# A graph network on one core: which earlier copy a count quad waits for in the dense sweeps

## The edit

The condition that moves the awaited quad one further on held for all quads 8 and 10 to 15 of a loop block, and now holds for quad 8 alone. Quad 8 still waits for the copy of quad 7, and quad 9 for the copy of the rows. Quads 10 to 15 wait for the copy of the quad two before them, where they waited for that of the quad just before. The first two blocks of a sweep ("static") and all else are as they were.

```diff
@@ count_quad, TensorE's stream @@
                     if not static and q == ROWS_AFTER + UNITS:
                         pe.wait_ge(rows_copied, k * (NT - 2) + s - 1)
                     elif q >= UNITS:
-                        quad_copied(pe, k, s, q - UNITS + (not static and q > ROWS_AFTER))
+                        quad_copied(pe, k, s, q - UNITS + (not static and q == ROWS_AFTER + 1))
                     elif not static or s:
                         quad_copied(pe, k, s - 1, QUADS - UNITS + q)
```

## The program it belongs to

```python
# 12500 nodes, 412500 edges (200000 pairs in both directions, and self loops)
def _aggregate(x, src, dst, num_nodes):
    return jax.ops.segment_sum(x[src], dst, num_segments=num_nodes)

def _L0_gnn_ref(x, edge_index):
    h = _aggregate(x, src, dst, num_nodes)      # sweep k = 0
    h = jax.nn.relu(h)
    h = _aggregate(h, src, dst, num_nodes)      # sweep k = 1
    return h

h = jnp.maximum(_layernorm(x, axis=-1), 0.0)
x = x + _L0_gnn_ref(h, edge_index)
h = jnp.maximum(_layernorm(x, axis=-1), 0.0)
x = x + _L1_gnn_ref(h, edge_index, edge_attr_64, ...)   # MLP over edges, mean per node, MLP
return x
```

## The kernel as it stood

| what | before |
|---|---|
| median of 3 runs | 6453.35 us (6452.27 to 6455.07) |
| profiled execution | 6455.88 us, span 6454.2 us |
| both dense sweeps, first to last start of L1112 | 384.3 to 3772.8 us |
| one loop block: `make_rows` to `make_rows` in the chain that ended last | 2016.75 to 2033.99 us |
| busy in 1000 to 2073 us (1073 us) | PE 877.32, DVE 648.31, ACT 704.22, POOL 593.97 us |
| granted TensorE clock in that stretch | 1.00 |
| DMA share in that stretch | 0.29 |

### Profiler output for the unedited kernel

One profiled execution on the slowest core, in us unless ns is written; L12 is line 12 of the kernel. 1 busy time (PEld: TensorE's weight loads), 2 busy tenths in 40 slices (PEclk: granted clock), 3 DMA queues, 4 the chain that ended last, 5 costly groups with the idle time before them and its releaser, 6 DMA issues.

```text
span 6454.2 us, 237478 instructions
## 1 busy us (share of the span) xinstructions
PE 4918.9 (76%) x84724; PEld 4406.3 (68%) x84725; DVE 4623.0 (72%) x9533; ACT 3304.3 (51%) x6033; POOL 3786.8 (59%) x3742
## 2 busy tenths in 40 slices
PE   0768888888886888888888876777777777777778
PEld 0757777777776777777777765666666666666668
DVE  6676666666665666666666658989889898898984
ACT  1056666666666666666666644333333333333333
POOL 3635555555554455555555527777777777777760
PEclk5889999999999999999999978999999999999996
DMA  3032232232233132232322113333333333333331
GB/s 103 15 67 53 52 62 53 52 62 53 52 64 66 36 63 52 57 59 52 59 56 53 31 48 77 85 83 86 81 82 85 82 83 82 82 85 82 84 75 29
DMA packets 573330, 416.71 MB, mean 65 GB/s; under 512 B 144518, under 2 KB 467241, under 8 KB 572112
## 3 DMA queue, kind: packets, MB, share of 16 engines
q1 hardware_dynamic: 466364, 300.00, 21.1%
q0 software_dynamic: 106384, 109.91, 7.6%
HBM read 260.43 MB, written 148.78 MB: 63 GB/s over the span
## 4 chain that ended last, share of the span: by engine, by line
PE 38%; DVE 23%; issue 17%; ACT 17%; DVEq 3%; DMA 1%; SPq 0%; ACTq 0%
PE psum L1139 13%; PE psum L1112 11%; ACT rows L885 9%; ACT x_rows L885 7%; DVE key_words L1746 5%; PE psum L1123 3%; DVE key_words L1737 3%; DVE key_words L1736 2%; PE psum L1250 2%; DVE key_words L1756 2%; DVE hit L1784 2%; PE psum L1238 2%; DVE rows L1686 1%; DVE x_rows L1686 1%; DVE key_words L1752 1%
## 5 line engine op out<-in xcount | busy, mean ns | idle before, releaser
L789 POOL DMA_INDIRECT ring<-table,staged x1688 | 1764.2, 1045 | 723.2 <-issue 628.0
L775 POOL DMA_INDIRECT cells<-arena,stage_words x768 | 885.2, 1153 | 857.7 <-ACT arena L890 618.5
L885 ACT CAST rows<-psum 128x784 bf16<-128x784 f32 x1372 | 1076.4, 815 | 485.7 <-PE psum L1112 483.8
L885 ACT CAST x_rows<-psum 128x784 bf16<-128x784 f32 x1372 | 1068.9, 816 | 479.0 <-PE psum L1112 478.9
L775 POOL DMA_INDIRECT cells<-edge_rows_b,stage_words x768 | 887.6, 1156 | 703.7 <-ACT edge_rows_b L890 498.9
L1677 DVE TENSOR_TENSOR arena<-number_twice,key_words 128x2048 bf16<-128x2048 int16 (+1 forms) x1176 | 1218.8, 1091 | 7.5 <-issue 3.9
L1112 PE MATMUL psum<-arena 64*128 64x98 bf16 x18816 | 881.0, 207 | 280.9 <-ACT rows L885 118.1
L1139 PE MATMUL psum<-thirds,rows 64*128 64x192 bf16 x19208 | 1083.0, 245 | 0.0
L1139 PE MATMUL psum<-thirds,x_rows 64*128 64x192 bf16 x19208 | 1075.1, 245 | 5.4 <-ACT x_rows L885 0.8
L1250 PE MATMUL psum<-key_words 128*65 128x160 f32 x4992 | 911.4, 306 | 85.4 <-DVE arena L1765 79.7
L1238 PE MATMUL psum<-thirds,key_words 128*128 128x192 bf16 x4800 | 612.5, 249 | 472.2 <-DVE key_words L1737 392.8
(11 more groups left out here) (232 smaller groups left out, 6139.4 us busy)
## 6 DMA issues: line engine op xcount, KB each, us to landing
cells<-col_ab SPq DMA_DIRECT2D x48, 1690.0 KB
stage_words<-cells SPq DMA_DIRECT2D x1248, 65.0 KB
key_words<-in_attr SPq DMA_DIRECT2D x211, 256.0 KB
attr_now<-in_attr SPq DMA_DIRECT2D x192, 256.0 KB
ring<-table,staged POOLq DMA_INDIRECT x1688
cells<-arena,stage_words POOLq DMA_INDIRECT x768, 2.2
cells<-edge_rows_b,stage_words POOLq DMA_INDIRECT x768
table<-rows SPq DMA_DIRECT2D x2, 1568.0 KB, 8.1
```

The lines of the kernel that those rows point to most:

```text
L775: pool.indirect_dma_start(cells.rearrange("d p (c w) -> (d p c) w", w=EDGE), bass.IndirectOffsetOnAxis(ap=slot_rows[:, c * TILES + t:c * T ...
L789: pool.indirect_dma_start(ring[:, r, j, :], None, tables[2], bass.IndirectOffsetOnAxis(ap=staged[:, r, j:j + 1], axis=0),).then_inc(gather ...
L885: nc.scalar.copy(slot_counts(b, q), quad_counts(unit_of(s, b, q))).then_inc(copied_a[k], 1)
```

## A guess before measuring

TensorE's counts and applies were to set the pace, ScalarE close behind. Savings of 3.1 and 0.6 us made 3.7 a block, taken as 3.55; over 192 blocks 682 us, so 6453 - 682 = 5771 us, range 5730 to 5850.

## On the chip

The kernel now needs 8.9% less time.

The changed kernel takes 5877.7 us (median of 4 runs, 5871.73 to 5889.42) against 6454.21 us before on the same chip (6452.27 to 6455.18): ratio 0.9109, 95% interval 0.9094 to 0.9125. That is 576.5 us less, or 576.5 / 192 = 3.00 us per loop block. The forecast was 5771 us (range 5730 to 5850): the direction held, the size did not.

A forecast was written before the change was run, and what follows sets the result against it.

The forecast's parts named there:

- what limited before: Quads 10 to 15 of a loop block: TensorE and ScalarE take turns, 1.40 us a step, TensorE idle 0.4 to 0.55 us.
- the new pace: Quads 10 to 15 get the first half's pace: five steps from quad 10 to 15 take 3.85 us, not 6.98, saving 3.1.
- no second limit of TensorE's or ScalarE's own: In quads 2 to 7 neither engine waits for the other's latency: 0.75 us a step, ScalarE's copies 0.76 us each.
- My cut from the worked-out 3.7 to 3.55: Saving per 17.24 us loop block lowered from 3.7 to 3.55 us for the quad VectorE copies and some lost overlap.
- the term of 0.6 us for an earlier quad 10: Quad 10 waits for the copy before copy 9, so it starts near 2019.5 instead of 2020.11, 0.6 us earlier.
- the step that said GpSimd still has room: GpSimd's scatters of one loop block span 11.4 us, so a block of 13.7 us still leaves it room.

## Review

### Why the prediction was right in direction and wrong in size

**Right: what limited before, and the new pace.** The prediction said that TensorE and ScalarE took turns in quads 10 to 15, and that five steps would fall from 6.98 to about 3.85 us. They fell to 3.77 us, 3.2 us less. The wait and its removal were read rightly, and this part lay on the path in full.

**Right: no second limit of TensorE's or ScalarE's own.** With four of GpSimd's eight scatters per block left out, the changed kernel took 5733.28 us, with blocks of 13.3 us. TensorE alone would thus have allowed more than the forecast 3.55 us a block: 3.80 were measured. My cut from the worked-out 3.7 to 3.55, for the quad that VectorE copies and some lost overlap, was not needed.

**Wrong: the term of 0.6 us for an earlier quad 10.** The forecast added to the 3.1 us of the five steps that quad 10 would start 0.6 us earlier. It starts 3.41 us after the projection of the edge rows, against 3.43 us before: the term came out as 0.02 us. TensorE now waits 0.65 us ahead of quad 9 for ScalarE's copy of the edge rows, and this copy waits for GpSimd. With half of GpSimd's scatters left out, quad 10 started 2.72 us after the projection, so the term is there when GpSimd is out of the way. A second loss was not in the sum at all: in one block of fourteen GpSimd pauses 1.9 to 3.1 us between two scatters, and the block takes 16.1 to 18.9 us, on average 0.2 us a block. Thus 3.2 us for the steps, nothing at quad 10 and 0.2 us given back make the measured 3.0.

**Wrong: the step that said GpSimd still has room.** It set the 11.4 us in which a block's scatters are issued against a block of 13.7 us. GpSimd's round is longer than its scatters. It goes on with two small copies, then waits for ScalarE's copy of the next block's edge rows, which itself waits for those small copies, and only then scatters again. After the change this round is 10.70 us of scatters, 1.85 us of copies and 1.47 us until the next scatter: 14.02 us, and the blocks took 14.0 us. With the scatters and copies as they were before, and the 1.47 us as measured after, the round with no slack in it comes to 11.43 + 0.35 + 1.47 = 13.25 us, an estimate; so the room was 0.45 us and not 2.3. That would still just have fitted a block of 13.7 us; the next point took it away.

**Wrong by omission: the copies' duration depends on what runs beside them.** They took 0.23 and 0.22 us before, when VectorE was idle, and 0.9 to 1.0 us after in most blocks, because they now begin just as VectorE starts a row of marks, which are tensor_tensor operations with both inputs in SBUF. With VectorE's marks made to wait for the copies, these were back at 0.23 and 0.22 us and the kernel took 5836.1 us, a gain of 630.0 us over the kernel before on that chip where the change alone gains 576.5 us. The Trainium skill, page "SBUF — State Buffer", section "🔬 SBUF: two separate sides", says: "A DVE instruction with two SBUF inputs contends with a GpSimd instruction that reads SBUF". The copies agree with it, 0.23 us beside an idle VectorE against 0.94 us under the marks.

**The main cause of the measured outcome.** The change took 3.00 us off each of 192 blocks on average (576.5 us) by letting TensorE count a quad while ScalarE copies the one before. It did not take 3.8 us because GpSimd's serial round of 14.0 us, through ScalarE's edge-row copy, became the limit: with two more small copies in that round the gain over the kernel before fell to 334.8 us, and with half of its scatters left out it rose to 728.7 us. The same can be had with all work done: with the small copies placed between the fourth and fifth scatter and the 1690 KB fill of the cells cut into four parts the kernel took 5740.45 us (ratio 0.8879). Either way the lost time, about 0.8 us a block or 150 us, is accounted for. How it divides between the serial order and the stretched copies is not settled exactly. Keeping the marks away from the copies won back 54 us, but it also pushed the marks onto the scatters (mean 1072 to 1146 ns), so 54 us is what that repair brought and not the full price of the overlap. Changing the order, with the fill in parts, won back 145 us although the copies were still stretched (0.46 and 0.78 us on average). That points to the hand-over: in these runs the stretch cost time where ScalarE's edge-row copy had to wait for it, and hardly elsewhere.

### What to carry to other kernels

When a wait on the critical path is removed, price the whole loop of every other engine, with its small instructions and the hand-overs through a third engine, and compare the new period with that loop, not with the engine's main work. An off-path engine that shows 5.4 us of waiting per block, as GpSimd did, can be hiding a loop (13.25 us) only a little shorter than the period that is left (13.7 us). A gain of nothing from a repair may be two effects of equal size: the single blocks (13.3 us, and every fourth mostly 16 to 18 us) told this where the total did not.

### What the runs showed of the hardware that was not expected

- GpSimd copies of 128x8 elements took 0.22 to 0.24 us in every loop block before and a median of 0.88 to 0.99 us after, with the same code. The phase between the engines had moved, and it stays there in nearly all blocks; that it is held there because GpSimd's round and the blocks wait for each other is my reading and was not tested.
- Indirect scatters issued by GpSimd took 0.96 us undisturbed and 1.3 to 2.0 us when slowed beside the same marks, though not each of them was: with the marks held back, two scatters in a row took 1.30 and 1.70 us under one row of marks.

```profile
1242.15 1.30 POOL L775 DMA_INDIRECT cells<-edge_rows_b,stage_words  x1 [2.19 <-ACT edge_rows_b L890]
1243.75 1.70 POOL L775 DMA_INDIRECT cells<-edge_rows_b,stage_words  x1 [0.30 <-issue]
```

```profile
1240.49 4.13 DVE L1677 TENSOR_TENSOR arena<-number_twice,key_words 128x2048 bf16<-128x2048 int16 x4 [1.22 <-POOL edge_rows_b L770]
```

- A 1690 KB fill by SyncE held back the landing of GpSimd's small scatters, with the two copies placed early, so far that a wait for them lasted 6.28 us; as four parts of 390 to 455 KB, one per block, it caused no such wait in either sweep.
- GpSimd pauses between two of its scatters in every kernel here, mostly about once in fourteen blocks, with no wait in the profile: 2.06 us in most cases before, up to 3.1 us after, up to 7.7 us with half of the scatters left out. The cause is open.
